# Three attention stages on eight cores: where values and maxima stand ahead of a stage's first scores

### What is the reference?

```python
def attention(q, k, v, mask=None):          # per head
    logits = einsum("qd,kd->qk", q, k)      # scaled
    if mask is not None:
        logits = logits + mask
    p = softmax(logits)                     # row maximum, exp, sum
    return einsum("qk,kd->qd", p, v)

xn = rmsnorm(x); cn = rmsnorm(ctx)
x = xn + attention(xn @ wq.T, cn @ wk.T, cn @ wv.T) @ wo.T + bo               # L0
h = layernorm(x)
x = x + attention(h @ q_w.T + q_b, h @ k_w.T, h @ v_w.T + v_b, mask) @ o_w.T + o_b      # self
h = layernorm(x)
x = x + attention(h @ cq_w.T + cq_b, ctx @ ck_w.T, ctx @ cv_w.T + cv_b) @ co_w.T + co_b # cross
h = layernorm(x)
x = x + gelu(h @ fc1_w.T + fc1_b) @ fc2_w.T + fc2_b
```

### Which lines change?

It acts in three places. In L0, one value instead of three stands in gaps between the max job of pass 0 and its first step, and with it 1 gap instead of 3 that carry maxima of pass 1; values 9 to 12 lie in steps 0 to 3 of pass 0, where values 11 and 12 lay in steps 0 and 1. Four other jobs and loads stand one step later. Ahead of self, four cross values instead of six stand ahead of the first masked maxima (pass 8), and the other two in the gaps with those maxima; the maxima of pass 9 lie half in a gap and half in step 0 of pass 8, and their max job is in step 1 instead of step 0. In cross, six values instead of four stand in the gaps with the maxima of pass 16 (one gap instead of three has the doubled matmuls), and one value and 2 gaps instead of three values and 4 gaps stand between its max job and its first step.

With the weights, 4 of the 32 maxima of pass 1 are ahead of the first step of L0 and 28 in steps 0 to 3 (before: 9 and 23), and 5 of the 32 of pass 17 are ahead of the first step of cross and 27 in its steps 0 to 3 (before: 9 and 23).

```diff
     gap(smalls=[Job("max", of=PASSES[0])]).loads += [("row", 0), ("row", 1), ("late", 0, 8)]
-    soon = [gap(one) for one in values[8:11]]
+    soon = [gap(values[8])]
...
     steps(PASSES[0:8])
...
-    for i in (0, 1):
-        at[0, i].fills.append(values[11 + i])
+    for i, one in enumerate(values[9:13]):
+        at[0, i].fills.append(one)
...
-    near(0, 9).loads.append(("late", 24, 99))
-    near(0, 3).fills.append(Job("xturn", L0, 1))
-    near(0, 5).fills.append(Job("query0", L0, 1))
-    near(0, 8).loads += [("queries", 2), ("queries", 3)]
+    near(0, 10).loads.append(("late", 24, 99))
+    near(0, 4).fills.append(Job("xturn", L0, 1))
+    near(0, 6).fills.append(Job("query0", L0, 1))
+    near(0, 9).loads += [("queries", 2), ("queries", 3)]
...
-    gap(*cross_values[0:6]).act_loads = True
-    maxima(PASSES[8], [gap(), gap()])
+    gap(*cross_values[0:4]).act_loads = True
+    maxima(PASSES[8], [gap(cross_values[4]), gap(cross_values[5])])
     gap(smalls=[Job("max", of=PASSES[8])])
-    maxima(PASSES[9], [gap(), gap()])
+    soon = gap()
...
     steps(PASSES[8:16])
-    at[8, 0].mids.append(Job("max", of=PASSES[9]))
+    maxima(PASSES[9], [soon, at[8, 0]])
+    at[8, 1].mids.append(Job("max", of=PASSES[9]))
...
-    maxima(PASSES[16], [(near(7, 2), 4), (near(7, 3), 8)] + [(gap(*some), 3) for some in ([], cross_values[6:7], [], cross_values[7:8], [],
-                                                                                            cross_values[8:9], cross_values[9:10])])
+    maxima(PASSES[16], [(near(7, 2), 4), (near(7, 3), 8)] + [(gap(*some), 3) for some in (cross_values[6:7], [], cross_values[7:8], cross_values[8:9],
+                                                                                            cross_values[9:10], cross_values[10:11], cross_values[11:12])])
     near(7, 2).max_late = True
     for slot in slots[-7:]:
         slot.times = 1 if slot.fills else 2
     gap(smalls=[Job("max", of=PASSES[16])])
-    soon = [gap(one) for one in cross_values[10:13]] + [gap()]
+    soon = [gap(one) for one in cross_values[12:13]] + [gap()]
```

### Where does the old version spend its time?

One profiled execution on the slowest core, in us unless ns is written; L12 is line 12 of the kernel. 1 busy time (PEld: TensorE's weight loads), 2 busy tenths in 40 slices (PEclk: granted clock), 3 DMA queues, 4 the chain that ended last, 5 costly groups with the idle time before them and its releaser, 6 DMA issues. The chain is left out here.

```text
span 565.4 us, 11422 instructions; the slowest of 8 cores (553.1 to 565.4 us)
## 1 busy us (share of the span) xinstructions
PE 497.5 (88%) x4133; PEld 231.3 (41%) x4133; DVE 392.2 (69%) x959; ACT 369.2 (65%) x651; POOL 108.6 (19%) x126
## 2 busy tenths in 40 slices
PE   3688999999999978997889788898989999988898
PEld 2553333343333433572344343333333333334376
DVE  3546788989999822338999838798658979981120
ACT  2641188978889777440878473287567979977822
POOL 5200030100780000051555442201000000010010
PEclk9998699999999999996999799899578979999999
DMA  7056743108100013244132010091010000000000
GB/s 209 14 143 118 100 140 86 31 1 223 46 3 1 1 30 90 68 112 103 44 63 46 2 49 0 9 197 37 1 46 4 2 1 1 2 2 1 1 20 19
DMA packets 30162, 29.23 MB, mean 52 GB/s; under 512 B 5252, under 2 KB 26741, under 8 KB 30101
## 3 DMA queue, kind: packets, MB, share of 16 engines
q1 hardware_dynamic: 28861, 27.73, 20.9%
q10 hardware_dynamic: 1248, 0.79, 0.6%
HBM read 21.71 MB, written 6.42 MB: 50 GB/s over the span
## 5 line engine op out<-in xcount | busy, mean ns | idle before, releaser
L1178 DVE TENSOR_REDUCE part_max<-psum 128x1 f32<-128x401 f32 (+1 forms) x512 | 257.8, 564 | 37.3 <-PE psum L1635 36.6
L1393 ACT ACTIVATE probs<-psum,score_scale 128x512 f32<-128x512 f32 (+1 forms) x416 | 252.9, 691 | 47.0 <-PE psum L1585 45.2
L1667 PE MATMUL psum<-probs,values_ctx 128*17 128x256 f32 (+1 forms) x1664 | 136.8, 402 | 5.5 <-ACT o_sum L1427 3.1
L1635 PE MATMUL psum<-keys_cross,queries 48*128 48x401 f16 (+1 forms) x265 | 77.2, 364 | 6.9 <-DVE part_max L1178 4.2
L1635 PE MATMUL psum<-keys_l,queries 48*128 48x401 f16 (+1 forms) x256 | 74.5, 350 | 6.0 <-DVE part_max L1178 2.4
L1585 PE MATMUL psum<-queries,keys_cross 50*128 50x256 f16 (+1 forms) x416 | 55.1, 291 | 2.4 <-ACT probs L1393 1.2
L1585 PE MATMUL psum<-queries,keys_l 50*128 50x256 f16 (+1 forms) x416 | 50.2, 273 | 3.6 <-ACT probs L1393 2.3
L1002 POOL TENSOR_TENSOR t_rstd<-t_spread,neg_half 128x2 f32<-128x2 f32 x6 | 4.2, 708 | 240.5 <-DVE t_spread L1289 240.5
L1667 PEld LDWEIGHTS psum<-probs,values_ctx 128*17 128x17 f32 (+1 forms) x1664 | 28.4, 96 | 53.7 <-issue 46.1
L1635 PEld LDWEIGHTS psum<-keys_cross,queries 48*128 48x128 f16 x265 | 22.6, 97 | 66.4 <-DVE part_max L1178 38.2
L976 POOL TENSOR_TENSOR probs<-probs,masks 128x512 f32<-128x512 f32 x32 | 40.7, 1273 | 44.4 <-ACT probs L1399 44.4
(11 more groups left out here) (153 smaller groups left out, 540.3 us busy)
## 6 DMA issues: line engine op xcount, KB each, us to landing
keys_cross<-k_parts_cross SPq DMA_DIRECT2D x12, 200.1 KB, 4.8
masks<-in_L_xattn_fc_w SPq DMA_DIRECT2D x2, 1024.0 KB, 13.5
keys_cross<-in_ctx_T SPq DMA_DIRECT2D x2, 800.5 KB, 7.4
probs<-in_ctx SPq DMA_DIRECT2D x3, 512.0 KB, 9.4
queries<-q_parts_self SPq DMA_DIRECT2D x24, 64.0 KB, 2.3
k_parts_L<-mask_parts SPq DMA_DIRECT2D x6, 200.5 KB, 4.3
k_parts_cross<-keys_self SPq DMA_DIRECT2D x6, 200.5 KB, 2.9
keys_l<-k_parts_L SPq DMA_DIRECT2D x6, 200.1 KB, 7.1
```

The lines of the kernel that those rows point to most:

```text
L1178: op = nc.vector.tensor_reduce(dst, bank(use)[:, 0:cw], AX.X, ALU.max)
L1393: nc.scalar.activation(weights_of(c), bank(use)[0:r], ACT.Exp, scale=score_scale[0:r, SC[one.st]:SC[one.st] + 1]).then_inc(use.read[0], 1)
L1635: mm = nc.tensor.matmul(bank(use)[:, 0:cw], queries_h[e * PW:e * PW + KP, unit.slot, b, qt * P:(qt + 1) * P], keys(st)[e * PW:e * PW + KP, ...
L1667: last = nc.tensor.matmul(o_ps[32 * j:32 * j + VH, part * HQ:(part + 1) * HQ], values(st)[0:r, unit.g, t, one.head(j), :], probs[0:r, of.n ...
```

### How long did it take before?

| | before |
|---|---|
| time, median of 3 runs | 576.88 us (575.52 to 621.49) |
| time of the profiled execution | 567.24 us |
| its span, slowest core (all cores) | 565.4 us (553.1 to 565.4) |
| TensorE matmul (PE) busy | 497.5 us (88%) |
| TensorE weight load (PEld) busy | 231.3 us (41%) |
| VectorE (DVE) busy | 392.2 us (69%) |
| ScalarE (ACT) busy | 369.2 us (65%) |
| GpSimd (POOL) busy | 108.6 us (19%) |
| maxima reductions, L1178 | 512 of 564 ns mean |
| exp, L1393 | 416 of 691 ns mean |
| granted TensorE clock, by core | 0.936 to 0.957 |

### What was expected?

It took the busiest engine behind each place, mostly VectorE in the first steps of L0 and cross, as the bound. Gains of 0.7 (L0), 0.9 (self) and 2.0 (cross) sum to 3.6 us: 576.9 to 573.3 us, range 569.5 to 577.

### Did it help?

The kernel now needs 2.5% more time.

The changed kernel is slower: 582.95 us median against 575.52 us. The ratio, over undisturbed runs only, is 1.0247 with a 95% interval of 1.0202 to 1.0291.

What follows compares the result with a forecast made beforehand.

Steps and rivals of the forecast that it cites:

- worth only what the busiest engine behind it lets through: All three places: work moves from gaps without exp into steps, so the busiest engine behind limits each gain; sum 3.6 us.
- forecast 0.7 us gained: Start of L0: first scores 3 us earlier, most of it given back in steps 0 to 3; 0.7 us kept.
- forecast were 3: L0: with one value gap instead of three, first scores start near 67 instead of 70.1 us, 3 us earlier.
- most of the 3 us is given back: L0, steps 0 to 3: five more reductions of 0.49 us and two more values, VectorE already reducing without pause; 0.7 kept.
- forecast 0.9 us gained: Self: 1.8 us from two fewer values, 0.4 held back, 1 us from turn to scores, 1.5 us taken back; net 0.9.
- 0.4 us taken for the loads of keys: Ahead of self's first masked maxima: key loads may hold back 0.4 of the 1.8 us from two fewer values.
- taken at 1.5 us: Self: the max job of pass 9, a step later and close ahead of pass 9, takes back 1.5 us.
- The way to slower that the prediction named: Pass 9's scores delayed by 4.6 us, and VectorE-bound first steps of L0 and cross give back their gains; about 579 us.
- forecast 2 us gained: Cross: some 1.5 of 2.6 us idle goes before the first step, plus about 0.5 us idle between gaps; net 2.
- the sum had 5.6 us: Cross, turn to first step's maxima stream: 5.6 us with six VectorE reductions, 3 us, leaving 2.6 us idle.

### Why was the prediction wrong?

It forecast 573.3 us, a gain of 3.6 us from three places: the start of the first attention stage (L0), the gap ahead of the second (self), and the gap ahead of and start of the third (cross). Each was priced by how busy the engines were, at the durations of the trace before. Measured was a loss: 582.95 after 575.52 us, ratio 1.0247.

**The main cause.** TensorE stood at its lower clock, 1.2 instead of 2.4 GHz (below: half clock), for 73 us of the three stages instead of 35.5 (mean of eight cores). Over 76 cores of ten kernels the length of L0 grows by 0.39 us with each such us, that of self by 0.35 and of cross by 0.34, so this is 13.5 us (an estimate from these lines), of the 14.5 by which the mean span grew; in cross it is the whole of the stage's loss, 161.8 to 168.2 us. The step that failed is the first one, that each place is "worth only what the busiest engine behind it lets through". It took the speed of that engine as given, and the values and doubled matmuls in the gaps as work that could be thinned at no cost. They also kept TensorE busy. In the last 6 us ahead of cross's first scores it was busy 5.8 us before and 3.5 us after, and the half clock in the next 25 us rose from 2.6 to 19.6 us. With the cross edits made alone it was 16.2 us; with ten useless matmuls put into those gaps besides, it fell to 8.6 us and the stage from 167.8 to 163.5 us (medians of the cores; 162.6 before). The Trainium skill, in "TensorE: Matmul & The Clock Gate", Part 1, says that a hardware monitor sets the clock of the array to full or to half by how busy it has lately been; the traces of before and after agree, with granted clocks of 1.00 and 0.50 and nothing between. (In two of the experiments' profiles, two cores each also stood at 0.81, for up to 61 us at a stretch.)

**L0, forecast 0.7 us gained.** The earlier start was sized well: first scores came 2.9 us earlier, forecast were 3. What failed is the term "most of the 3 us is given back", 2.3 us for five more maxima reductions and two more value jobs in the first steps: the stage grew by 10.9 us, of which 5.7 go with the half clock and 5.2 do not. Two things were missing besides the clock. Without the half clock, the maxima moved alone cost 2.2 us, the values moved alone 2.4 us, and both together 3.6 us: for either move this is about the time of the work moved (2.5 and 2.2 us), not the hidden fraction of it that was forecast. And the query projection of the second half (query0), one step later, held its PSUM bank into a full step: 1.25 us of wait, behind which the clock fell again, for 6.8 or 10.2 us. With this job and the three others that the L0 edits put a step later back in their places, the wait was 0.21 us and that fall was gone. The rest is the first stretch at the half clock. In the 25 us behind the first scores it was 1.0 us before, 5.5 with only the maxima moved, 3.5 with only the values moved, and 9.8 with the whole change. With both moves and the earlier start all cores entered the steps at the low level and stayed there until 74.7 us or later; before, the low level ended between 66.1 and 74.5 us, on five of eight cores ahead of the first scores. Repeated matmuls in the gap ahead of them did not end it (10.8 us between 66 and 80 us after 12.1). Which wait of TensorE holds it down there stays open, and the early start was not tried by itself.

**Self, forecast 0.9 us gained.** The gap ahead of self shrank by 1.8 us; forecast were 2.4, with 0.4 us taken for the loads of keys; ahead of the first maxima of pass 9 TensorE now waits 1.66 us on core 1 for such a load (0.2 us at most before). The mis-sized term is the max job of pass 9, the second pass of self. This job turns and stores the row maxima that the scores of the pass need, and placing it a step later was taken at 1.5 us: with the self edits made alone the stage grew from 75.8 to 81.3 us. Pass 9 starts 13.6 us behind pass 8 instead of 8.5. Eight maxima instead of four now fall into the first step of pass 8 and make it long, the max job comes one step later, and its rows are waited for 1.87 us. The way to slower that the prediction named, that the scores wait for "the full trip of 4.6 us" from turn to scores, was nearly the size (5.2 us by the mean of the cores); it was named as the unlikely case.

**Cross, forecast 2 us gained.** The gap became 3.4 us shorter, more than forecast; the sum had 5.6 us from the turn of the maxima (359.72) to 365.80, which are 6.1 us, and so started from too little idle time. That steps 0 to 3 carry four more maxima cost nothing measurable by itself: the line through cross, 154.4 us + 0.34 per us of half clock, fits the kernels with and without the change alike (the two alone give bases of 154.3 before and 154.1 us after). The stage's loss is the clock.

Without the longer half clock the change would be worth about +0.9 us by this estimate (gaps -8.1, stages +9.0): no gain either, but within a quarter of a per cent.

### What carries over to other kernels?

Where TensorE's granted clock shows two levels, a gap ahead of a stage is priced not only by what waits in it but by how busy TensorE is through it: in cross a thinner gap that ended in a wait for a row store put the start of the stage at half clock, for 13.7 or 20.5 us on every core. Look at the clock of the first 25 us of a stage, on all cores, before and after. When a job moves by one slot, check which of its buffers the next slot needs; and when the last maxima ahead of a pass move into its neighbour's steps, count the trip of their rows to the pass that needs them.

### What was not expected of the hardware?

- The lower level lasts long where TensorE is nearly always busy: on core 1 after the change one stretch was 30.7 us, from 52.5 us to 13 us behind the first scores of L0, and another 20.5 us from the start of cross, where TensorE shows 24.46 of 25 us busy. The busy share hardly tells the levels apart (23.91 of 25 us before, at full clock); the count of matmuls does, 171 after 236.
- The Trainium skill, "TensorE: Matmul & The Clock Gate", section "HAM oscillation", describes how waits for a DMA between groups of matmuls bring the clock down again each time. The traces show the like for a wait of another kind: with only the L0 edits made TensorE waited 1.24 us on core 0, to 98.03, for a reader of a bank, and the clock fell at 99.2; where that wait was 0.21 us, the clock stayed up on this core. On 24 of 24 cores with the longer wait the clock fell within 2.3 us of its end.
- A us at half clock costs a stage less than the 0.5 us that it would cost work set by TensorE alone: 0.39 us in L0, 0.35 in self, 0.34 in cross.
- The time at the low level differs from core to core of one chip by tens of us with the same instructions (6.8 to 34.1 us in cross before), and sets which core is the slowest.
